# First mixture of experts: slots sorted by expert, scatters and gathers in the order of rank, three gather buffers

## The edit

- An expert's slots lie 1024 apart in the first table instead of 256, so a row over the capacity has a place of its own there; only the first 256 are loaded. The eight slots of a token are in descending order, so rank 7 belongs to the lowest expert.
- The scatters of a tile go out from rank 7 to rank 0. Those of the last tile have a semaphore for each rank, and the rows of expert e are loaded when rank 7 - e has landed.
- The low parts of the gate-up weights of experts 0 and 1 are computed by VectorE within the last tile, and no longer by GpSimd.
- The look-up of the weights is cut in two; the second half, and the slots that the gathers use, are computed behind the low rows of experts 0 and 1.
- The gathers of rank k wait for the stores of experts up to 31 - k. Those of tiles 0 to 2 are put ahead of everything else that GpSimd does after the experts. There are three gather buffers.
- VectorE combines tile 1 before it adds tile 0's bias to queries, keys and values, and tile 2 before tile 1's.

```diff
+ROWS = 1024
 FAR = float(1 << 20)
+ROUND = float(3 << 22)
 
 E1, TOP1, I1 = 8, 2, 128
...
 
-        table = nc.dram_tensor("expert_rows", [E0 * CAP, D], F32, kind="Internal").ap()
+        table = nc.dram_tensor("expert_rows", [E0 * ROWS, D], F32, kind="Internal").ap()
         results = nc.dram_tensor("expert_results", [E0 * CAP, D], F32, kind="Internal").ap()
         qkv_flat = nc.dram_tensor("qkv_flat", [TILES, 3, 2, SLOT * D], F32, kind="Internal").ap()
         ctx_flat = nc.dram_tensor("ctx_flat", [TILES, 2, S * D], F32, kind="Internal").ap()
@@ -189,11 +191,15 @@
             room_used += n
...
-                sp.wait_ge(scattered[u], 16 * TOP0 * (TILES // 2))
+                sp.wait_ge(scattered[u], 16 * TOP0 * ((TILES - 1 + 1 - u) // 2))
+
+            def rows_complete(e):
+
+                sp.wait_ge(rank_moved[TOP0 - 1 - e], 16)
+
             for u in range(2):
+                rows_complete(u)
                 load_rows(u, u)
...
             def next_gate_up(e, u):
-                sp.wait_ge(gu_low_ready, e - 1)
+                sp.wait_ge(gu_low_ready, e - 3)
...
             for u in range(2):
-                next_gate_up(u + 2, u)
+                sp.wait_ge(gu_low_first, u + 1)
+                load_gate_up(u + 2, u)
+                rows_complete(u + 2)
                 next_rows(u + 2, u)
             for k in range(2):
+                rows_complete(k + 4)
                 next_rows(k + 4, k)
                 next_gate_up(k + 4, k)
                 next_down(k + 2, k)
+            for e in range(6, TOP0):
+                rows_complete(e)
...
-                steps.mark(nc.vector.tensor_scalar(r_over[u][:], cnt, float(CAP), FAR, ALU.is_ge, ALU.mult))
-                steps.mark(nc.vector.tensor_tensor(r_slots[u][:], cnt, cols("slot_base"), ALU.add))
-                steps.wait()
-                steps.do(nc.vector.tensor_tensor(r_slots[u][:], r_slots[u][:], r_over[u][:], ALU.add))
+                steps.do(nc.vector.tensor_tensor(r_slots[u][:], cnt, cols("slot_base"), ALU.add))
...
-            def shares():
+            def shift_logits():
                 steps.do(nc.vector.tensor_tensor(r_share[:], r_logits[:], r_top[:, :, 0:1].to_broadcast([P, TILES, E0]),
                                                  ALU.subtract))
                 ve.sem_inc(logits_shifted, 1)
+
+            def shares():
+
                 ve.wait_ge(shares_ready, 1)
                 steps.do(nc.vector.scalar_tensor_tensor(r_share[:], r_kept[:], 0.5, r_share[:], ALU.is_ge, ALU.mult))
                 steps.do(nc.vector.tensor_reduce(r_total[:], r_share[:], AX.X, ALU.add))
                 steps.do(nc.vector.reciprocal(r_total[:], r_total[:]))
-                steps.do(nc.vector.tensor_tensor(r_share[:], r_share[:], repeat(r_total[:], E0), ALU.mult))
-                steps.do(nc.vector.scalar_tensor_tensor(r_share[:], r_kept[:], FAR, r_share[:], ALU.is_lt, ALU.mult))
+                steps.mark(nc.vector.tensor_tensor(r_share[:], r_share[:], repeat(r_total[:], E0), ALU.mult))
+                steps.do(nc.vector.tensor_tensor(r_logits[:], r_kept[:], spread(cols("slot_base"), TILES), ALU.subtract))
+                steps.do(nc.vector.scalar_tensor_tensor(r_share[:], r_logits[:], float(CAP), r_share[:], ALU.is_lt, ALU.mult))
+
+            def look_up_weights(n):
                 half = TILES // 2
-                for n in range(2):
-                    at = slice(half * n, half * (n + 1))
-                    shape = [P, half, TOP0, E0]
-                    pick = work[n][:].rearrange("p (t k e) -> p t k e", t=half, k=TOP0)
-                    steps.do(nc.vector.tensor_tensor(pick, r_kept[:, at, :].unsqueeze(2).to_broadcast(shape),
-                                                     r_slot[:, at, :].unsqueeze(3).to_broadcast(shape), ALU.is_equal))
-                    steps.do(nc.vector.tensor_tensor(pick, pick, r_share[:, at, :].unsqueeze(2).to_broadcast(shape),
-                                                     ALU.mult))
-                    steps.mark(nc.vector.tensor_reduce(weights[:, at, :], pick, AX.X, ALU.add))
-                steps.wait()
-                for u in range(2):
-                    steps.mark(nc.vector.memset(hid_b[u][0:P - F0B, :], 0.0))
-                steps.wait()
+                at = slice(half * n, half * (n + 1))
+                shape = [P, half, TOP0, E0]
+                pick = picks.rearrange("p (t k e) -> p t k e", t=half, k=TOP0)
+                steps.do(nc.vector.tensor_tensor(pick, r_kept[:, at, :].unsqueeze(2).to_broadcast(shape),
+                                                 r_slot[:, at, :].unsqueeze(3).to_broadcast(shape), ALU.is_equal))
+                steps.do(nc.vector.tensor_tensor(pick, pick, r_share[:, at, :].unsqueeze(2).to_broadcast(shape),
+                                                 ALU.mult))
+                steps.do(nc.vector.tensor_reduce(weights[:, at, :], pick, AX.X, ALU.add))
+
+            def find_used_slots():
+                steps.mark(nc.vector.tensor_scalar(unused[:], weights[:], 0.0, FAR, ALU.is_le, ALU.mult))
+                steps.do(nc.vector.tensor_scalar(moved[:], r_slot[:], 1.0 / ROWS, -0.5, ALU.mult, ALU.add))
+                steps.do(nc.vector.tensor_scalar(moved[:], moved[:], ROUND, None, ALU.add))
+                steps.do(nc.vector.tensor_scalar(moved[:], moved[:], -ROUND, float(CAP - ROWS), ALU.add, ALU.mult))
+                steps.do(nc.vector.scalar_tensor_tensor(moved[:], r_slot[:], -1.0, moved[:], ALU.add, ALU.add))
+                nc.vector.tensor_tensor(used_slots[:], moved[:], unused[:], ALU.add).then_inc(weights_ready, 1)
+
+            def low_weights(e):
+                ve.wait_ge(gu_high_ready, e + 1)
+                nc.vector.tensor_tensor(gu_low[e][:], gu_w[e][:].rearrange("p k n -> p (k n)"), gu_high[e][:].bitcast(F32),
...
                     head_results(t)
+                if t == TILES - 1:
+                    for u in range(2):
+                        low_weights(u)
...
+            shift_logits()
             find_slots(TILES - 1)
             shares()
+            look_up_weights(0)
...
             for u in range(2):
                 low_rows(u, u)
+            look_up_weights(1)
+            find_used_slots()
...
                 stream = H[:, t, :]
                 if t > 0:
-                    ve.wait_ge(gathered[t % 2], 16 * TOP0 * ((t + 1) // 2 if t % 2 else t // 2))
-                for k in range(TOP0):
+                    ve.wait_ge(gathered[t % 3], 16 * TOP0 * (t // 3 + (1 if t % 3 else 0)))
+                for k in reversed(range(TOP0)):
                     if t == 0:
-                        ve.wait_ge(first_gathered[k], 16)
-                    ins = nc.vector.scalar_tensor_tensor(stream, gathered_rows[t % 2][:, k, :], weights[:, t, k:k + 1],
+                        ve.wait_ge(rank_moved[k], 32)
+                    ins = nc.vector.scalar_tensor_tensor(stream, gathered_rows[t % 3][:, k, :], weights[:, t, k:k + 1],
                                                          stream, ALU.mult, ALU.add)
-                    if k < TOP0 - 1:
+                    if k > 0:
                         steps.do(ins)
...
-            for t in range(2):
+            for t in range(3):
                 combine(t)
                 statistics_of_stream(t)
                 new_rows(t)
-                add_qkv_bias(t)
-            combine(2)
-            statistics_of_stream(2)
-            new_rows(2)
+                if t > 0:
+                    add_qkv_bias(t - 1)
...
-                for k in range(TOP0):
+                for k in reversed(range(TOP0)):
                     pool.indirect_dma_start(table, bass.IndirectOffsetOnAxis(ap=slots[:, t, k:k + 1], axis=0),
-                                            row[t % 2][:], None, bounds_check=E0 * CAP - 1,
-                                            oob_is_err=False).then_inc(scattered[t % 2], 16)
+                                            row[t % 2][:], None, bounds_check=E0 * ROWS - 1, oob_is_err=False
+                                            ).then_inc(rank_moved[k] if t == TILES - 1 else scattered[t % 2], 16)
...
-                if t == TILES - 1:
-                    for u in range(2):
-                        low_weights(u, u)
...
-            pool.wait_ge(late_loaded, 16 * len(late))
+
+            def gather_rank(t, k):
+
+                rows = (E0 - k) * CAP
+                pool.indirect_dma_start(gathered_rows[t % 3][:, k, :], None, results[0:rows, :],
+                                        bass.IndirectOffsetOnAxis(ap=used_slots[:, t, k:k + 1], axis=0),
+                                        bounds_check=rows - 1, oob_is_err=False
+                                        ).then_inc(rank_moved[k] if t == 0 else gathered[t % 3], 16)
+
+            def gather_early(t, k):
+
+                last = E0 - 1 - k
+                pool.wait_ge(y_stored[0], 16 * (last // 2 + 1))
```

(88 more changed lines are left out.)

## The program it belongs to

```python
probs = softmax(x @ gate_weight.T)            # 32 experts
topw, topi = top_k(probs, 8)
topw = topw / topw.sum(-1, keepdims=True)
oh = one_hot(topi.reshape(-1), 32)
pos = (cumsum(oh, axis=0) * oh).sum(-1) - 1   # place in the expert
buf = zeros((32, 256, 256)).at[flat_e, pos].set(repeat(x, 8), mode='drop')
gate, up = split(einsum('ech,efh->ecf', buf, gate_up_proj))
eo = einsum('ecf,ehf->ech', silu(gate) * up, down_proj)
tok_out = eo.at[flat_e, pos].get(mode='fill', fill_value=0)
out = (tok_out * flat_w[:, None]).reshape(N, 8, H).sum(1)
h = h + out                                   # then layernorm and attention
```

## The kernel as it stood

| what | before |
|---|---|
| median of three runs | 584.66 us |
| the profiled execution | 582.48 us, span 580.7 us |
| PE busy | 404.0 us (70%) |
| DVE busy | 367.8 us (63%) |
| ACT busy | 248.8 us (43%) |
| POOL busy | 245.7 us (42%) |
| PE busy in tenths, 40 slices | 5899988865049999999913345466536454689991 |
| PEclk in tenths, 40 slices | 9999998865559999999965667777567765799998 |

### One profiled run, no edit

The page is one execution under the profiler, slowest core; times in us unless marked ns, Lnnn a source line. Parts: engine busy times, 40 slices in busy tenths (PEclk is TensorE's granted clock), DMA queues, the critical chain, the costliest instruction groups (busy, mean ns, idle before and its releaser), DMA issues.

```text
span 580.7 us, 9832 instructions
## 1 busy us (share of the span) xinstructions
PE 404.0 (70%) x3221; PEld 348.7 (60%) x3221; DVE 367.8 (63%) x850; ACT 248.8 (43%) x491; POOL 245.7 (42%) x245
## 2 busy tenths in 40 slices
PE   5899988865049999999913345466536454689991
PEld 4778877634049999999911123344324343679991
DVE  5767776653829999999932456765565432745442
ACT  1255554443218788888710023334244432322230
POOL 0105666464715454454337885444711003224420
PEclk9999998865559999999965667777567765799998
DMA  7994111111147999999642667645554201133301
GB/s 290 407 398 174 57 62 59 46 59 50 44 152 219 296 306 321 318 314 322 237 137 77 110 117 122 103 75 107 85 70 61 27 10 35 31 138 109 109 0 55
DMA packets 102238, 82.85 MB, mean 143 GB/s; under 512 B 69406, under 2 KB 74942, under 8 KB 102078
## 3 DMA queue, kind: packets, MB, share of 16 engines
q1 hardware_dynamic: 96062, 69.58, 40.5%
q0 software_dynamic: 6144, 12.87, 7.4%
HBM read 56.40 MB, written 29.94 MB: 149 GB/s over the span
## 4 chain that ended last, share of the span: by engine, by line
PE 44%; DVE 20%; issue 14%; POOL 8%; DMA 7%; ACT 5%; SPq 2%; DVEq 0%; POOLq 0%; ACTq 0%
PE psum L1406 34%; POOL spare L1339 5%; DVE H L890 4%; PE psum L1722 4%; ACT L1087 2%; PE psum L1548 2%; DMA spare<-expert_results,slots 1%; PE psum L1454 1%; DMA gate_w<-in_gate_w 1%; POOL w_low L1312 1%; DMA ctx_flat<-CX 1%; PE psum L1417 1%; POOL expert_rows L1305 1%; DMA room<-comb_flat 1%; DMA y_rows<-ctx_flat 1%
## 5 line engine op out<-in xcount | busy, mean ns | idle before, releaser
L1312 POOL TENSOR_TENSOR w_low<-gu_w,w_high 128x768 fp32r<-128x768 f32 x32 | 59.2, 1853 | 66.7 <-ACT w_high L1129 66.7
L1305 POOL DMA_INDIRECT expert_rows<-row,slots x64 | 63.6, 994 | 52.3 <-issue 26.9
L1406 PE MATMUL psum<-N_high,w_high 128*128 128x256 f32 (+1 forms) x264 | 83.0, 314 | 2.6 <-POOL N_low L1357 1.1
L1406 PE MATMUL psum<-N_low,w_high 128*128 128x256 f32 (+1 forms) x264 | 80.1, 303 | 0.0
L1406 PE MATMUL psum<-N_high,w_low 128*128 128x256 f32 (+1 forms) x264 | 79.8, 302 | 0.0
L1339 POOL DMA_INDIRECT spare<-expert_results,slots x64 | 65.9, 1030 | 31.7 <-issue 17.9
L1406 PEld LDWEIGHTS psum<-N_high,w_high 128*128 128x128 f32 x264 | 51.3, 194 | 3.5 <-issue 2.6
L1406 PEld LDWEIGHTS psum<-N_low,w_high 128*128 128x128 f32 x264 | 51.3, 194 | 0.0
L1406 PEld LDWEIGHTS psum<-N_high,w_low 128*128 128x128 f32 x264 | 51.2, 194 | 0.0
L1087 ACT ACT_TABLE_LOAD x35 | 44.9, 1283 | 9.8 <-DMA tok_b<-in_tok_b 9.2
L890 DVE SCALAR_TENSOR_TENSOR H<-spare,weights,H 128x256 f32<-128x256 f32 x64 | 32.0, 500 | 17.4 <-DMA spare<-expert_results,slots 15.6
(11 more groups left out here) (210 smaller groups left out, 1044.2 us busy)
## 6 DMA issues: line engine op xcount, KB each, us to landing
gu_w<-in_gu_w SPq DMA_DIRECT2D x32, 384.0 KB, 4.1
expert_rows<-zeros SPq DMA_DIRECT2D x2, 4096.0 KB, 23.0
dn_w<-in_dn_w SPq DMA_DIRECT2D x32, 256.0 KB, 3.3
xrows<-expert_rows SPq DMA_DIRECT2D x32, 256.0 KB, 3.7
expert_results<-y_rows SPq DMA_DIRECT2D x32, 256.0 KB, 3.6
gu_w<-in_w SPq DMA_DIRECT2D x9, 384.0 KB, 3.1
room<-comb_flat SPq DMA_DIRECT2D x4, 784.0 KB, 5.2
qkv_flat<-work SPq DMA_DIRECT2D x8, 384.0 KB, 2.5
```

What stands on the lines that cost most here:

```text
L1305: pool.indirect_dma_start(table, bass.IndirectOffsetOnAxis(ap=slots[:, t, k:k + 1], axis=0), row[t % 2][:], None, bounds_check=E0 * CAP - ...
L1312: nc.gpsimd.tensor_tensor(gu_low[u][:], gu_w[u][:].rearrange("p k n -> p (k n)"), gu_high[u][:].bitcast(F32), ALU.subtract).then_inc(gu_lo ...
L1406: mm = nc.tensor.matmul(dst, a, b, start=(n == 0), stop=(n == len(terms) - 1))
```

## Forecast, written ahead of the run

Two gaps around the experts, in which TensorE stands still, were taken to bound the kernel where the change acts. Taking off both gains, 584.7 - 12.1 - 17 = 555.6, gave near 556 us, range 551 to 567.

## Measured

The edit saved 3.2% of the run time.

The kernel after took 565.44 us (median of four, 563.59 to 566.25) against 584.38 us for the kernel before beside it: ratio 0.9678, interval 0.9646 to 0.9711. A second set on another chip gave 562.36 us against 585.51 us (0.9626, 0.9542 to 0.9709). The profiled execution took 563.59 us, with a span of 561.8 us.

A forecast was written before the change was run, and what follows sets the result against it.

The forecast's parts named there:

- 12.1 at the start of the experts: Gap before the first gate-up matmul: 9.6 us of scatters off the path and slots 2.5 us sooner, 12.1 us gained.
- 17 behind them: Gap behind the experts: the first scores, at 342.90 us before, estimated to come 17 us sooner instead of 9.
- Expert 0 waits for rank 7 alone, so 9.6 us of scatters leave the path: Before the first gate-up matmul: rank 7's scatter goes out first and only it is awaited, not all eight; 9.6 us gained.
- The second half of the look-up is put in while TensorE works: Start of the experts: the first half of the weight look-up fits behind the slots, the second runs during TensorE work.
- The slots come 2.5 us sooner, since GpSimd's two subtractions no longer stall the mask: Last tile's slots, at 151.30 us before: subtractions run earlier on VectorE, the mask takes about 0.2 us, not 2.68.
- Most gathers go out in the idle 13.35 us, and after the last store only rank 0 is wanted: 9.2 us: Behind the experts: most gathers of tiles 0 and 1 go out early, 1.3 us each; tile 0's last product 9.2 us sooner.
- From tile 3 on the gain is carried to the end: Second attention from tile 3: TensorE and VectorE hand over as before, keeping the gain; late tile 3 gathers cost 5 to 8 us.
- The fear that gathers within the last experts would stall VectorE, with 588 us: Last experts: roughly 13 gathers stall VectorE 2.5 us each, eating the whole gain, about 588 us; chance of slower 0.02.

## Looking back

### Why the prediction was right, and where its steps failed

The prediction was 556 us, range 551 to 567, out of a sum of 29 us: 12.1 at the start of the experts and 17 behind them. The kernel took 565.44 us, near the slow end of the range, and 562.36 us in a second set. The direction and both places were right; 18.9 us were won instead of 29, and 23.2 in the second set. In the profiled execution 11.2 us were won up to the last expert's result and 10.7 from there to tile 7's normalised rows, and 3.0 were lost behind them.

**The main cause of the gain is that the gathers go out while the last experts run.** With every gather held until all results were stored and all else as after, the stretch from the last result's copy to tile 7's normalised rows took 135.0 us, as long as before (134.2), against 123.5 with early gathers: about 11 us, the largest single part of the gain. That kernel took 569.96 us; beside it a kernel with early gathers and two buffers took 559.57. The earlier end of the experts gave the other 11.2 us: 5.4 from slots that are ready sooner, and most of the rest from the wait by rank.

**"Expert 0 waits for rank 7 alone, so 9.6 us of scatters leave the path": nearly right at the first matmul, wrong at the end.** The first gate-up matmul came 14.0 us sooner (155.78 against 169.80 us): 5.4 from the slots and 8.6 between the slots and the matmul. The last expert's result came only 11.2 us sooner (283.59 against 294.78). With the wait for all scatters put back alone, the stretch from the last tile's slots to the last expert's result took 142.2 us instead of 137.7: the wait by rank was worth about 4 us. That the 11.2 us are so near the 12.1 predicted is in part luck: slots that came 2.9 us sooner than predicted made up for what the next step lost.

**"The second half of the look-up is put in while TensorE works": this step failed, and it took those microseconds back.** It holds VectorE until it is wanted for the first hidden rows, and TensorE stood 2.97 us before the third expert. The look-up takes 3.7 us; behind it the slots for the gathers were held for another 1.5 us beside a GpSimd subtraction. Where all scatters were waited for, the same look-up fell into the gap and that wait was 0.54 us. With the second look-up left out the wait was 0.63 us and the stretch 134.3 us, some 3.7 us shorter.

**"The slots come 2.5 us sooner, since GpSimd's two subtractions no longer stall the mask": right, but only half of it.** The mask took 0.18 us instead of 2.68. The slots came 5.4 us sooner in all (145.89 against 151.30). The rest was not in the sum: each tile's slots need a comparison and an addition less. With these steps and the subtractions put back, the slots came at 153.9 us instead of 145.1 and the kernel took 570.12 us instead of 562.36. From the start of the mask to the slots a tile without a stall took 1.26 us instead of 1.58; seven tiles of 0.3 us would be some 2.2 us, an estimate, of the 3.1 that the slots of tile 6 were ahead of the kernel before. Why they were 6.3 us ahead of the kernel with the steps put back was not isolated.

**"Most gathers go out in the idle 13.35 us, and after the last store only rank 0 is wanted: 9.2 us": the queue was mis-sized.** Thirteen gathers stand ahead of tile 0's rank 0. From 274.50 to 292.68 us they took 18.2 us, 1.4 each, more than the idle time; with the gathers late they took 1.3 each. In the kernel before the first gather followed the last result's copy by 3.9 us (294.78 to 298.64); by that rank 0 could have gone at about 287.5 us. Tile 0's last product was 15.2 us sooner, of which 11.2 were the experts' and 4.0 the gathers', not 9.2.

The estimate that the first scores would move by 17 us beside the experts' part was near: 25.4 us sooner in all (317.51 against 342.90), so 14.2 beside the 11.2. Tiles 1 and 2 made up for tile 0: the last of the 24 gathers of tiles 0 to 2 went out at 306.03 us instead of 332.85, in part because other work of GpSimd no longer stands ahead of tile 2's eight; it had put 5.2 us between the 16th and the 17th gather, which are now 1.3 us apart.

**"From tile 3 on the gain is carried to the end": this step failed.** The lead over the kernel before was 25.8 us at tile 2's normalised rows, 21.6 at tile 4's and 21.9 at tile 7's; beside the experts' 11.2 that leaves 10.7. So it was lost between tiles 2 and 4, and kept from there on. VectorE now combines tile 2 before it adds tile 1's bias; that holds the transfers of SyncE's in-order queue, and TensorE waited 4.55 us for tile 0's attention results, where it had waited 1.81 us before the change. With the bias first again the wait was 1.75 us, and tile 4's normalised rows came 61.0 us behind the last result's copy instead of 64.3. That kernel took 556.89 us instead of 562.36, but only some 2 us of this lie in the stretch up to tile 7's rows.

Another order leaves a gain unused, as it did in the kernel before. GpSimd issues the gathers of tiles 4 to 7 behind work that waits for VectorE, so VectorE waited 1.1 to 1.3 us for each of tiles 5 to 7, though their buffers were free; before the change it waited 1.79 and 1.54 us for tiles 6 and 7. With those gathers first the waits vanished, and the stretch took 118.9 us instead of 123.5. The third buffer itself brought nothing: with two the same stretch took 122.5 us and the kernel 559.57.

**The last 3.0 us**, behind tile 7's normalised rows, lie in part in a load that the change does not touch: the combining weights of the second mixture took 6.21 us to come in this execution and 4.25 us before. In a second trace of the same kernel they took 4.09 us, and the stretch lost 0.5 us instead of 3.0. So most of it is scatter between executions; with late gathers the load took 5.90 us and the stretch was 151.8 us, as before the change, so the load is not all of it. The rest stays open.

The fear that gathers within the last experts would stall VectorE, with 588 us, did not come true: the stretch from the slots to the last result was 137.7 us with early gathers and 138.1 with late ones.

### What to carry to other kernels

Work that was hidden in a gap is no longer free when the gap is closed: list what ran in it, and find the engine that it will hold up next. When a queue of equal issues is moved ahead of the event it waited for, count how many stand before the one that is on the path, at the issue rate. And another buffer pays only if the issuing engine's own order reaches the transfer before the buffer is free.

### What the runs showed of the hardware

- A short VectorE step can be held for as long as a GpSimd operation lasts. The mask, 0.18 us alone, began at 147.19 us and took 2.68 us, until 149.87, beside two GpSimd subtractions that ran until 149.83; in the kernel after a step of 64 elements took 1.70 us, until 163.19, beside a subtraction that ended at 163.14. The Trainium skill, "SBUF — State Buffer", section "Who interferes with whom", says that a `tensor_scalar` in a two-port mode and a GpSimd instruction take a shared pair of ports in turn, and the second one is blocked for the whole of the first; both rows agree. The two subtractions began at 146.3 and 148.0 us, and the mask was held through the second too. That either step was in such a mode no row shows.
- A gather of 128 rows of 1 KB kept GpSimd for 1.31 us (1.00 busy and 0.30 between), and its data was used 3.0 us after its issue began (306.03 to 309.08), so 2.0 us after GpSimd was done. The Trainium skill, "DMA: Bandwidth & Descriptors", section "Anatomy of one DMA — SWDGE (gpsimd) path", puts the fixed cost of a transfer issued from GpSimd, setup and completion together, at about 2.0 us. Behind GpSimd's own part the row agrees; counted from the start of the issue it is 3.0 us.
- A gather's issue took 0.99 to 1.50 us in the thirteen ahead of tile 0's rank 0, beside the last experts and VectorE's first products, and 0.99 to 1.04 us in the same thirteen when they were held until the experts' results were stored.
- The load of the second mixture's combining weights took either 4.1 to 4.4 us or 5.9 to 6.2 us in ten traces, 6.21 and 4.09 us in two of the same kernel.
